# A decoder layer on one core: norm statistics, sums and scalings moved between engines, and a new order around them

**Profiler page.** The page is one execution under the profiler, slowest core; times in us unless marked ns, Lnnn a source line. Parts: engine busy times, 40 slices in busy tenths (PEclk is TensorE's granted clock), DMA queues, the critical chain, the costliest instruction groups (busy, mean ns, idle before and its releaser), DMA issues.

```text
span 808.3 us, 11354 instructions
## 1 busy us (share of the span) xinstructions
PE 782.7 (97%) x3840; PEld 634.5 (78%) x3844; DVE 614.4 (76%) x972; ACT 243.3 (30%) x354; POOL 414.4 (51%) x252
## 2 busy tenths in 40 slices
PE   3999999889999999999999999999999999999998
PEld 3988977347888888888888888888888888888886
DVE  4555699998787677777787878887878777787864
ACT  5457545766132131221203030312121222212030
POOL 2944389604999984352535344444444352525340
PEclk9999999999999999999999999999999999999999
DMA  9125503000011211111111111111111111111104
GB/s 330 67 93 203 174 1 107 1 8 8 2 57 53 59 53 59 53 59 52 58 52 56 38 41 33 52 58 52 58 52 58 52 58 52 58 52 52 52 10 198
DMA packets 22614, 53.20 MB, mean 66 GB/s; under 512 B 4544, under 2 KB 6592, under 8 KB 22464
## 3 DMA queue, kind: packets, MB, share of 16 engines
q1 hardware_dynamic: 22448, 51.86, 18.5%
q10 hardware_dynamic: 144, 1.05, 0.4%
HBM read 48.70 MB, written 4.19 MB: 65 GB/s over the span
## 4 chain that ended last, share of the span: by engine, by line
PE 89%; DVE 6%; ACT 2%; DMA 1%; issue 1%; POOL 0%; SPq 0%; ACTq 0%
PE bank L1649 13%; PE bank L1650 13%; PE bank L1651 13%; PE bank L1554 11%; PE bank L1556 11%; PE bank L1555 11%; PE bank L1396 4%; PE bank L1398 4%; PE bank L1397 4%; PE bank L1563 2%; PE bank L1545 2%; ACT xn L647 1%; DVE stats L954 1%; DVE xn L1049 1%; PE bank L1409 1%; DMA W_raw<-wqkv 1%
## 5 line engine op out<-in xcount | busy, mean ns | idle before, releaser
L1649 PE MATMUL bank<-w_hi,h_hi 128*128 128x512 f32 x448 | 176.3, 393 | 0.0
L1650 PE MATMUL bank<-w_lo,h_hi 128*128 128x512 f32 x448 | 175.1, 391 | 0.0
L1651 PE MATMUL bank<-w_hi,h_lo 128*128 128x512 f32 x448 | 174.4, 389 | 0.0
L1172 DVE TENSOR_TENSOR x<-bank,x 128x512 f32<-128x512 f32 x208 | 133.4, 684 | 50.1 <-PE bank L1651 50.1
L526 POOL TENSOR_TENSOR lo_r<-r,slot 128x512 fp32r<-128x512 f32 x52 | 67.7, 1302 | 168.8 <-ACT slot L724 168.8
L1651 PEld LDWEIGHTS bank<-w_hi,h_lo 128*128 128x128 f32 x448 | 84.1, 188 | 18.0
L1649 PEld LDWEIGHTS bank<-w_hi,h_hi 128*128 128x128 f32 x448 | 84.1, 188 | 15.7
L1650 PEld LDWEIGHTS bank<-w_lo,h_hi 128*128 128x128 f32 x448 | 84.4, 188 | 15.1
L1554 PE MATMUL bank<-xT_hi,slot 128*128 128x512 f32 x240 | 95.0, 396 | 0.0
L1555 PE MATMUL bank<-xT_lo,slot 128*128 128x512 f32 x240 | 93.6, 390 | 0.0
L1556 PE MATMUL bank<-xT_hi,lo_r 128*128 128x512 f32 x192 | 74.8, 390 | 0.0
(11 more groups left out here) (179 smaller groups left out, 1595.8 us busy)
## 6 DMA issues: line engine op xcount, KB each, us to landing
r<-w SPq DMA_DIRECT2D x56, 256.0 KB, 3.5
w_raw<-w SPq DMA_DIRECT2D x28, 512.0 KB, 4.0
x<-x_in SPq DMA_DIRECT2D x8, 512.0 KB, 10.8
ctx_raw<-ctx_in SPq DMA_DIRECT2D x8, 512.0 KB, 4.0
xn<-ctx_in SPq DMA_DIRECT2D x8, 512.0 KB, 4.9
out<-x SPq DMA_DIRECT2D x7, 512.0 KB, 2.7
W_raw<-wqkv SPq DMA_DIRECT2D x6, 512.0 KB, 11.0
c_raw<-c SPq DMA_DIRECT2D x112, 16.0 KB, 2.0
```

What stands on the lines that cost most here:

```text
L1172: nc.vector.tensor_tensor(x[:, t, c], bank[unit_banks(g)[p]][:, :], x[:, t, c], ALU.add).then_inc(unit_added, 1)
L1649: nc.tensor.matmul(dst, h_hi[:, j, m], w2_hi[:, j, c], start=j == 0, stop=False)
L1650: nc.tensor.matmul(dst, h_hi[:, j, m], w2_lo[:, j, c], start=False, stop=False)
L1651: last = nc.tensor.matmul(dst, h_lo[:, j, m], w2_hi[:, j, c], start=False, stop=j == GJ - 1)
```

**Timings so far.**

| | before |
|---|---|
| median of three runs | 809.29 us (809.12 to 809.55) |
| the profiled execution's own time | 810.19 us |
| its span | 808.3 us |
| TensorE (PE) busy | 782.7 us, 97% |
| VectorE (DVE) busy | 614.4 us, 76% |
| ScalarE (ACT) busy | 243.3 us, 30% |
| GpSimd (POOL) busy | 414.4 us, 51% |
| chain that ended last, by engine | PE 89%, DVE 6%, ACT 2%, DMA 1%, issue 1% |

**Task.**

```python
x = x + attention(layernorm(x), Wqkv, bqkv, Wo, bo)     # norm 1; d = 256, one head
x = x + matmul(fake_quant(layernorm(x), s1, z1),        # norm 2
               fake_quant(ctx, s2, z2))
x = x + ffn(layernorm(x), c1, c2, w1, w2t)              # norm 3; c1, c2 pick one of each 64 hidden units

def layernorm(x, eps=1e-5):
    m, v = mean(x, -1), var(x, -1)
    return (x - m) / sqrt(v + eps)
def fake_quant(x, s, z):
    return (clip(round(x / s + z), 0, 255) - z) * s
```

**Modification.** Before norm 2 and norm 3, the add that completes a tile of x is done over the whole tile in one VectorE instruction instead of two halves, and for norm 2 (tiles 0 to 3) and norm 3 (all tiles) it also leaves the row sum; ScalarE then makes the variance by a Square with accumulation. Norm 2 (tiles 4 to 7) keeps bn_stats. The scaling of norm 3 goes from ScalarE to GpSimd. The pairwise add of the quantised context of batch 0 goes from VectorE to GpSimd, as single adds spread over its program. oT has a buffer for each batch, and O of batch 1 comes ahead of WO of tile 3. The first chain of norm 1 is cut into two; the first half of the value weights is rounded by VectorE; the first value product runs all hi*hi first, then both hi*lo, then lo*hi. TensorE transposes the identity 44 times before its first transposes of data. Column sums, context rounding and some loads stand elsewhere in the order.

```diff
-    for t in range(4):
-        jobs += both("WO", t)
-    jobs += both("O", 1) + both("CB", 0)
-    for t in range(4, 8):
-        jobs += both("WO", t)
-    jobs += both("CB", 1)
+    jobs += both("WO", 0) + both("WO", 1) + both("WO", 2) + both("O", 1) + both("WO", 3) + both("CB", 0)
+    jobs += both("WO", 4) + both("WO", 5) + both("CB", 1) + both("WO", 6) + both("WO", 7)
...
-CHAINS = [(0, 0, 2), (0, 2, 2), (0, 4, 4), (1, 0, 4), (1, 4, 2), (1, 6, 2), (2, 0, 4), (2, 4, 2), (2, 6, 2)]
+CHAINS = [(0, 0, 1), (0, 1, 1), (0, 2, 2), (0, 4, 4), (1, 0, 4), (1, 4, 2), (1, 6, 2), (2, 0, 4), (2, 4, 2), (2, 6, 2)]
...
+            def add_q2(b, i):
+
+                if i == 1:
+                    if b == 0:
+                        pool.wait_ge(bo_added, NT)
+                    pool.wait_ge(q2_done, KD * (b + 1))
                 else:
+                    pool.wait_ge(summing, b * (KD - 2) + i - 1)
+                add = q2_sum[b][:, :].bitcast(F32) if i > 1 else q2[b][:, 0, :]
+                nc.gpsimd.tensor_tensor(q2_sum[b][:, :], add, q2[b][:, i, :],
+                                        ALU.add).then_inc(q2_summed if i == KD - 1 else summing, 1)
...
                 if i == KD:
+                    add_q2(0, 1)
+                    add_q2(0, 2)
...
-                if i == NB * KD - 3:
-                    cut_Wo()
-                    sum_q2(0)
-            sum_q2(1)
+                if i == KD + 3:
+                    add_q2(0, 3)
+            add_q2(0, 4)
+            add_q2(0, 5)
+            cut_Wo()
+            add_q2(0, 6)
+            add_q2(0, 7)
+            for i in range(1, KD):
+                add_q2(1, i)
...
+            def norm3(t):
+
+                pool.wait_ge(rstd_ready, nth_chain(2, t) + 1)
+                if t >= 4:
+                    pool.wait_ge(mm_done, nth("T3", t - 4, 1) + 1)
+                nc.gpsimd.tensor_scalar(xn3[t % 4][:, :], x[:, t, :], rstd[:, t:t + 1], nmr[:, t:t + 1], ALU.mult,
+                                        ALU.add).then_inc(normed3, 1)
...
-            for i in range(4):
-                plain_lo(0, i)
+            for t in range(6):
+                norm3(t)
+            plain_lo(0, 0)
+            plain_lo(0, 1)
+            norm3(6)
+            norm3(7)
+            plain_lo(0, 2)
+            plain_lo(0, 3)
...
+            def variance(rnd, t):
+
+                n = nth_var(rnd, t)
+                act.wait_ge(mean_ready, n + 1)
+                if n >= 2:
+                    act.wait_ge(var_done, n - 1)
+                nc.scalar.activation(spread[:, n % 2, :], x[:, t, :], ACT.Square, bias=mean32[rnd][:, t:t + 1],
+                                     scale=1.0 / 32.0, accum_out=var[rnd][:, t:t + 1]).then_inc(var_done, 1)
...
             roots(0, 0)
-            hi_W(W_ORDER[0], 0)
+            roots(0, 1)
             norm(0, 0)
             norm(0, 1)
+            both(hi_T, 0, 0)
             hi_W(W_ORDER[0], 1)
-            both(hi_T, 0, 0)
             both(hi_T, 0, 1)
...
+            variance(1, 0)
+            variance(1, 1)
+            variance(1, 2)
             hi_O(1, 0)
             hi_O(1, 1)
+            variance(1, 3)
             roots(1, 0)
...
+            def mean_of(rnd, kind, t):
+
+                dve.wait_ge(bank_free, nth(kind, t, 1) + 1)
+                nc.vector.tensor_scalar(mean32[rnd][:, t:t + 1], row_sum[rnd][:, t:t + 1], -1.0 / (32 * D), None,
+                                        ALU.mult).then_inc(mean_ready, 1)
...
             def add_WO(t):
 
                 dve.wait_ge(bo_added, t + 1)
-                for n in range(2):
-                    dve.wait_ge(mm_done, nth("WO", t, n) + 1)
-                    c = slice(n * BANK, (n + 1) * BANK)
-                    free(nc.vector.scalar_tensor_tensor(x[:, t, c], job_bank("WO", t, n)[:, :], pinv[:, t:t + 1],
-                                                        x[:, t, c], ALU.mult, ALU.add))
+                dve.wait_ge(mm_done, nth("WO", t, 1) + 1)
+                if on_act(1, t):
+                    nc.vector.scalar_tensor_tensor(x[:, t, :], job_pair("WO", t), pinv[:, t:t + 1], x[:, t, :], ALU.mult,
+                                                   ALU.add, accum_out=row_sum[1][:, t:t + 1]).then_inc(bank_free, 2)
+                    mean_of(1, "WO", t)
+                else:
+                    nc.vector.scalar_tensor_tensor(x[:, t, :], job_pair("WO", t), pinv[:, t:t + 1], x[:, t, :], ALU.mult,
+                                                   ALU.add).then_inc(bank_free, 2)
...
             def add_XA(t):
 
                 dve.wait_ge(corr_added, t + 1)
-                for n in range(2):
-                    c = slice(n * BANK, (n + 1) * BANK)
-                    dve.wait_ge(mm_done, nth("XA", t, n) + 1)
-                    free(nc.vector.scalar_tensor_tensor(x[:, t, c], job_bank("XA", t, n)[:, :], s12, x[:, t, c],
-                                                        ALU.mult, ALU.add))
+                dve.wait_ge(mm_done, nth("XA", t, 1) + 1)
+                nc.vector.scalar_tensor_tensor(x[:, t, :], job_pair("XA", t), s12, x[:, t, :], ALU.mult, ALU.add,
+                                               accum_out=row_sum[2][:, t:t + 1]).then_inc(bank_free, 2)
+                mean_of(2, "XA", t)
...
-            dve.wait_ge(q2_done, KD)
-            nc.vector.tensor_tensor(pairs[:, :, :], q2[0][:, 0:KD // 2, :], q2[0][:, KD // 2:KD, :],
-                                    ALU.add).then_inc(pairs_added, 1)
             inverse_sums(1)
...
+            def first_values(between):
+
+                out = value_halves(0, 0)
+                cols = [slice(s * P, (s + 1) * P) for s in range(2)]
+                for s in range(2):
+                    if s == 0:
+                        pe.wait_ge(V_hi_done, 1)
+                    else:
+                        take_bank("V", 0, 0)
+                    pe.wait_ge(hi_done, nth_hi("T1", s, 1) + 1)
+                    for k in range(KD):
+                        if s == 0 and k == KD // 2:
+                            pe.wait_ge(W_hi_done, 1)
+                        nc.tensor.matmul(out[s], xT_hi[0][:, k, cols[s]], W_hi[:, 2, k, :], start=k == 0, stop=False)
+                for h in range(2):
+                    pe.wait_ge(W_lo_done, h + 1)
+                    for s in range(2):
+                        for k in range(h * KD // 2, (h + 1) * KD // 2):
+                            nc.tensor.matmul(out[s], xT_hi[0][:, k, cols[s]], W_lo[:, 2, k, :], start=False, stop=False)
+                for s in range(2):
+                    made("T1", s, 1)
+                    for k in range(KD):
+                        last = nc.tensor.matmul(out[s], xT_lo[0][:, k, cols[s]], W_hi[:, 2, k, :], start=False,
+                                                stop=k == KD - 1)
+                    if s == 0:
+                        between()
+                last.then_inc(mm_done, 1)
...
             pe.wait_ge(ident_ready, 1)
+            for i in range(WARM):
+                nc.tensor.transpose(bank[7][:, (i % 4) * P:(i % 4 + 1) * P], id_f[:, :], id_f[:, :])
             transpose_norm(0, 0)
             transpose_norm(0, 1)
-            project_v(0, 0, lambda: transpose_norm(0, 2))
+            first_values(lambda: transpose_norm(0, 2))
```

More of the change, by code:

```diff
@@ L30 @@
 EPS = 1e-5
+WARM = 44
 FLOOR = -2.0 ** 120
@@ L149, in decoder_layer @@
     pT_lo = at("pT_lo", 72, [P, TB, SB], F32R)
-    oT_hi = at("oT_hi", 80, [P, DC, SB], F32R)
-    oT_lo = at("oT_lo", 84, [P, DC, SB], F32R)
+    oT_hi = [at(f"oT_hi{b}", kb, [P, DC, SB], F32R) for b, kb in enumerate((80, 56))]
+    oT_lo = [at(f"oT_lo{b}", kb, [P, DC, SB], F32R) for b, kb in enumerate((84, 60))]
     Wo_raw = at("Wo_raw", 88, [P, DC, D], F32)
@@ L154, in decoder_layer @@
     Wo_lo = at("Wo_lo", 120, [P, DC, D], F32R)
-    pairs = at("pairs", 136, [P, KD // 2, D], BF16)
-    q2_sum = at("q2_sum", 88, [P, NB, D], F32R)
+    q2_sum = [at(f"q2_sum{b}", kb, [P, D], F32R) for b, kb in enumerate((200, 88))]
+    spread = at("spread", 152, [P, 2, D], BF16)
     ones_r = at("ones_r", 204, [P, P], F32R)
@@ L225, in decoder_layer @@
     cmax = small("cmax", [P, BANK // BLK], F32)
+    mean32 = {1: smax, 2: nbias}
+    var = {1: bmax, 2: cmax}
     with ExitStack() as ctx:
-        bank = [ctx.enter_context(nc.psum_tensor(f"bank{i}", [P, BANK], F32)) for i in range(8)]
+        banks = ctx.enter_context(nc.psum_tensor("bank", [P, 8 * BANK], F32))
+        bank = [banks[:, i * BANK:(i + 1) * BANK] for i in range(8)]
         score_bank = [bank[6], bank[7]]
-        mv = score_bank[0][:, 0:2 * NT].rearrange("p (t m) -> p t m", m=2)
-        newt, root, rstd_ps, nmr_ps = (score_bank[0][:, (2 + i) * NT:(3 + i) * NT] for i in range(4))
+        rinv, newt, root, rstd_ps, nmr_ps = (score_bank[0][:, i * NT:(i + 1) * NT] for i in range(5))
+        row_sum = {rnd: score_bank[0][:, (4 + rnd) * NT:(5 + rnd) * NT] for rnd in (1, 2)}
         u_bank = [bank[nth("U", 0) % RING], bank[U1_BANK]]
```

(140 more changed lines are left out.)

69 lines of the change are left out of this document (22 added, 47 removed).

**Estimate beforehand.** TensorE was taken to set the kernel's end, with VectorE the limit in the norms from 126.18 to 193.30 us. Gains of 2.0 + 1.6 + 6.5 = 10.1 us gave 799.2 us, range 795.5 to 803.5.

**Effect.** About level: a run takes 0.47% less time than it did.

The changed kernel takes 805.9 us (median of five runs, 805.85 to 806.61), beside 809.55 us for the kernel before in the same comparison (809.12 to 810.91). The ratio is 0.9953 with a 95% interval of 0.9938 to 0.9967: about 3.7 us faster, where 10.1 us were forecast. The profiled execution took 806.61 us and its span is 804.8 us.

A forecast was written before the change was run, and what follows sets the result against it.

The forecast's parts named there:

- The start: Value products at the start: high parts first, so the second half's GpSimd subtraction overlaps matmuls; 2.0 us of gain.
- The pairwise add: 100.76 to 109.81 us: TensorE idle 1.93 us behind VectorE's 6.32 us add; moving it to GpSimd gains 1.6 us.
- The two first terms together: Gains forecast for the start, 2.0 us, and for moving the pairwise add to GpSimd, 1.6 us.
- The norms: 126.18 to 193.30 us: VectorE is the limit; taking about 16 us of statistics from it gains TensorE 6.5 us.
- the first rival: Norms, experiments' Theory B: ScalarE's squares make it the limit; prediction had it about 52 us busy; no chance given.
- The clock: 126.18 to 193.30 us: mean granted clock of 0.97 costs about 2 us, counted within the 10.4 us to win.
- The case for slower: Norm 3: GpSimd scaling at some 2.4 us for each of 8 tiles; last transposes wait, some 813 us; chance 0.05.

**Why the forecast was right at the start and wrong in the norms.**

**The main cause.** The change took 11.4 us of work from VectorE in the stretch from the end of the output projection of tile 3 to the first feed-forward product (62.31 to 50.95 us busy) and the stretch did not get shorter (66.87 to 67.06 us), since the change also gave VectorE a new order in norm 2, in lines that the diff above does not show. That order put norm 3's first add and the small scale chain of tiles 6 and 7 ahead of the rounding of tile 5, which feeds TensorE, and the rounding of tile 2 and another small chain, which waited 1.49 us for its root, ahead of adds of the output projection. The rounding of tile 5 had its input at 145.9 us and ran at 152.37 us. With VectorE's order for norm 2 as before, and every instruction on the engine to which the change had moved it, the kernel took 800.94 us instead of 805.9, and the stretch 61.09 us instead of 67.06. The four moves were put back together; the trace shows the rounding of tile 5 late, but how much each move costs is not shown.

**The start: right in place, a little larger.** The forecast was 2.0 us from multiplying by the high parts first. The transposes of tile 4 of norm 1, behind the first products, stand in the chain at 37.41 us instead of 40.16: 2.75 us. The GpSimd subtraction left the chain, as was forecast. The size rested on ScalarE's last transposed high part of the first two tiles near 15 us; it was done at 13.3 us. The parts of the new start were not run apart, so what each of them gives is not shown.

**The pairwise add: right in mechanism, too large.** The forecast was 1.6 us from taking the 6.32 us add off VectorE. The transposes of the probabilities of batch 1 start 3.66 us earlier than before, of which 2.74 us were already there at those of batch 0. That leaves 0.9 us. Between the two, TensorE waits 0.36 us for the low part of v and 0.21 us for that of the probabilities, waits which the kernel before doesn't have there; the chain leads back from them to context tiles that came later, and to GpSimd's first two sums in front of them. That last link was read from the chain and not tested. The two first terms together were forecast at 3.6 us and measured at 3.66; that the sum fits so well is luck, as one term came out larger and the other smaller.

**The norms: the step that failed.** The prediction said of VectorE, busy for 62.56 of 67.12 us, "it is the limit", and concluded that TensorE should gain 6.5 us when 16 us of statistics leave it. The measured gain of the stretch is -0.2 us. With the norm work put back and the rest of the change kept, the kernel took 804.96 us, with VectorE busy for 44.39 of the 45.64 us up to norm 3, and still 4.7 us quicker there than the changed kernel with its emptier VectorE. The busy share showed that VectorE had little slack; it did not show that less work alone would shorten the stretch, and the prediction says nothing of what the new order on VectorE put in front of what.

With VectorE's order as before, the change did bring 66.87 - 61.09 = 5.8 us in this stretch, close to the 6.5 forecast. Of that the moved norm work makes about 4.1 us: with it put back, the stretch took 65.16 us. So most of the gain was there to be had, and the step that was missing is the order in which it could be taken.

**The other explanations.** ScalarE's load, the first rival: the prediction put it at about 52 us in the stretch, and it was 47.31 us. With the eight squares of norm 3 cut to a sixteenth, which took 6.4 us from it, the kernel gained 2.8 us of the missing time and kept a 2.41 us wait; ScalarE's squares lengthen a late queue. Contention of GpSimd with VectorE's roundings: with GpSimd's additions cut to a sixteenth the roundings took 0.64 to 0.69 us instead of up to 2.71 us, 2.1 us of gain. Both are parts of the delay, and neither had to be removed for the 5.0 us. One late copy on ScalarE: moved forward alone, it took away the longest wait of 3.48 us and the kernel took 806.22 us, with 2.58 us of wait at the next tile. And moving ScalarE's squares back behind its copies of tiles 4 and 5, on top of VectorE's better order, cost 3.8 us (804.73 against 800.94 us): two of VectorE's norm 3 chains then waited 4.55 and 1.64 us for their squares, with the adds of tiles 4 to 6 behind them, and TensorE waited 3.07 us for the PSUM banks of the add of tile 6.

**The clock.** The prediction counted about 2 us of slow clock in the kernel before as part of what could be won. In the profiled execution of the changed kernel it reappeared ten microseconds later, behind the new waits: after waits of 2.41 and 3.48 us a run of matmuls as long as one quantised product took 5.30 us instead of 3.62, with the granted clock at 0.50, the level of 1.2 GHz, in the slices from 159 to 161 us. With VectorE's order as before it was 1.00 throughout the stretch. But the missing time does not hang on the clock: two executions of the changed kernel had a mean granted clock of 1.000 and took 805.90 and 806.07 us, and two had 0.998 and took 805.85 and 805.87 us. Nor was the slow clock there to be won in every execution of the kernel before: of fifteen measured along with the experiments nine had 1.000, and took 808.36 to 810.24 us.

**The case for slower** was GpSimd's scaling of norm 3 at 2.4 us a tile. It took 1201 ns, near the 1154 ns estimated, and TensorE had no wait that ended with it. The time given for this case does not come out of its own words: 9 us more than is gained elsewhere would be some 818 us, not 813.

**What to carry to other kernels.**

To take work from an engine that is 93% busy need not shorten anything; ask of each of its instructions when its input was ready and when it ran. When work is moved, check on every engine with an in-order queue that what feeds the bottleneck is not put behind an instruction that waits or that serves a later stage: here this was worth 5 us, where the move of 11 us of work without it had not shortened the stretch. And the wait that the bottleneck shows names the last link only; moving that link alone shifted the wait by one tile.

**What the runs showed of the hardware.**

VectorE's rounding of a 128x1024 float32 tile in SBUF takes 0.64 to 0.69 us alone, and up to 2.71 us while GpSimd adds two float32 tiles. The longest ran from 134.70 to 137.41 us in the changed kernel, and GpSimd's additions of 2.7 us each followed one another from 128.80 us, so that one of them ended near 136.9 us, half a microsecond before the rounding did: it looks as if the rounding waited for that addition's end. Three roundings that started 0.05 us ahead of an addition took 0.69 us as well. With the additions cut to 64 columns the roundings were short; that shows the contention, and not how it is arbitrated. VectorE's adds out of PSUM show no such spread: 1273 to 1284 ns on average.

The Trainium skill says in "GPSIMD Engine Reference", section 1. Specifications, that GpSimd's SBUF interfaces are shared with VectorE and that they contend with VectorE instructions in a 2-port performance mode or with two SBUF inputs. The roundings' spread with and without GpSimd's additions agrees with that. The Trainium skill says in "VectorE: DVE Perf Modes", section Mode 2×_2P, that a float32 tensor_scalar on SBUF gets two results per cycle through both read ports; the rounding's 0.64 us for 1024 columns, beside 1.27 us for an add of 1024 columns out of PSUM, agrees.

VectorE's whole-tile add out of two PSUM banks takes 1279 ns, where two half-tile adds took about 735 ns each, and the row sum that it leaves costs another instruction of 142 ns.
